# A routed mixture of experts: shared expert ahead of the routed slots, slots gathered by a token list, results added to rows in DRAM

### What does this kernel compute?

```python
x: (4, 512, 512); W1, Wg, W2: (7, 512, 512); Ws1, Wsg, Ws2: (512, 512)
def _expert_ffn(x, w1, wg, w2):
    return silu(x @ w1) * (x @ wg) @ w2
output = _expert_ffn(x, Ws1, Wsg, Ws2)                    # shared expert
p = softmax(x @ gate_w + gate_b)
_, idx = top_k(p + biases, 3)
w = take_along_axis(p, idx); w = w / sum(w)
for e in range(7):                                        # routed experts
    w_e = sum(w * (idx == e), axis=-1)
    output = output + _expert_ffn(x, W1[e], Wg[e], W2[e]) * w_e[..., None]
# caller: x = x + _L1_ffn_ref(_layernorm(x), ...)
```

### Which lines change?

The shared expert leaves the slots. It now runs first, on transposed batches of 512 tokens in 16 blocks of 128 hidden columns, whose product comes out transposed, so that it needs no transposes of its own. Normalising, transposing and logits of the last two batches, and the routing arithmetic, are cut into parts that lie between these blocks. GpSimd no longer moves rows: it scatters 8-byte entries (token, weight) into a list in DRAM, with 48 indirect transfers; the list is read back whole. Each of the 54 slots then gathers its rows from `home` by the list, with an indirect transfer by GpSimd into the single `xs`; ScalarE applies the weight, and GpSimd adds the rows to `total_rows` in DRAM with an accumulating indirect transfer. GpSimd's order is gather(s), add_rows(s-2), gather(s+1), and so on. At the end four transfers copy `total_rows` to the output, DRAM to DRAM. The clearing of `slot_in` with zeros early in the kernel is gone. The diff, cut to its core:

```diff
-HALF = TILES // 2
-ROUTED_SLOTS = TOP_K * TOKENS // P + ROUTED - 1
...
-SLOTS = LAST_HALF + HALF
+SLOTS = TOP_K * TOKENS // P + ROUTED - 1
+BLOCKS = BATCH * KD
...
+            first = 0 if g == 0 else 4 * g - 2
+            found = []
+            for n in range(first, first + (2 if g == 0 else 4)):
+                found.append((2 + n // 5, n % 5) if n < 10 else None)
+            return found + [None] * (4 - len(found))
...
+            step(0, 1, None)
+            step(1, TABLE, TABLE)
+            with engine.Fori(2, SLOTS - 1) as s:
+                step(s, TABLE, TABLE)
+            step(SLOTS - 1, TABLE, TABLE)
+            step(SLOTS, None, TABLE)
...
+            sp.dma_start(slot_list, list_start).then_inc(list_begun, 16)
+            for t in range(TILES):
+                sp.wait_ge(xn_ready, t + 1)
+                sp.dma_start(home[P * t:P * t + P, :], rows[:, t % TPB, :]).then_inc(xn_stored[t % TPB], 16)
+                if t == TILES - 5:
+                    for m in range(3):
+                        sp.wait_ge(first_lo_ready[m], 1)
+                        load_weights(1, m)
+            bases = total_rows[0:TOKENS].rearrange("(b t p) n -> b p t n", b=BATCH, p=P)
             for b in range(BATCH):
...
+                if b == BATCH - 1:
+                    sp.wait_ge(scattered, 16 * TILES * TOP_K)
+                    sp.dma_start(listed[:], slot_list.rearrange("(s p) c -> p s c", p=P)).then_inc(list_loaded, 16)
+                sp.wait_ge(added, TPB * (b + 1))
+                sp.dma_start(bases[b], x_res[:, TPB * b:TPB * b + TPB, :]).then_inc(base_stored, 16)
+                if b == 0:
+                    sp.dma_start(total_rows[TOKENS:TOKENS + P], x_res[:, 0, :]).then_inc(base_stored, 16)
+            with sp.Fori(2, EXPERTS) as n:
+                for m in range(3):
+                    sp.wait_ge(w_lo_ready, n * 3 + (m - 2))
+                    load_weights(n, m)
+            sp.wait_ge(ys_added, 16 * SLOTS)
+            final = out.rearrange("b s n -> (b s) n")
+            for part in range(4):
+                part_rows = slice(part * SEQ, part * SEQ + SEQ)
+                sp.dma_start(final[part_rows], total_rows[part_rows]).then_inc(stored, 16)
+            sp.wait_ge(stored, 16 * 4)
...
+            def row_of(column):
+                return bass.IndirectOffsetOnAxis(ap=column, axis=0)
+            entries = entry[:].rearrange("p t c v -> p (t c) v")
+            pool.wait_ge(list_begun, 16)
+            pool.wait_ge(targets_ready, 1)
+            for i in range(TILES * TOP_K):
+                pool.indirect_dma_start(slot_list, row_of(target_row[:, i:i + 1]), entries[:, i, :], None)\
+                    .then_inc(scattered, 16)
+            pool.wait_ge(list_loaded, 16)
+            pool.tensor_copy(to_row[:], listed[:, :, 0]).then_inc(rows_known, 1)
+            pool.tensor_scalar(listed[:, :, 0], listed[:, :, 0], float(TOKENS - 1), None, ALU.min)\
+                .then_inc(rows_known, 1)
+            pool.wait_ge(rows_known, 2)
+            pool.tensor_copy(from_row[:], listed[:, :, 0]).then_inc(rows_known, 1)
+            pool.wait_ge(rows_known, 3)
+            for i in range(TPB):
+                pool.wait_ge(xn_stored[i], 16 * BATCH)
+            def gather(s):
+                if s:
+                    pool.wait_ge(x_turned, s)
+                pool.indirect_dma_start(xs, None, home, row_of(from_row[:, s:s + 1])).then_inc(xs_loaded, 16)
+            def add_rows(s):
+                pool.wait_ge(ys_ready, s + 1)
+                if s:
+                    pool.wait_ge(ys_added, 16 * s)
+                pool.indirect_dma_start(total_rows, row_of(to_row[:, s:s + 1]), ys, None, compute_op=ALU.add)\
+                    .then_inc(ys_added, 16)
+            gather(0)
+            gather(1)
+            pool.wait_ge(base_stored, 16 * (BATCH + 1))
+            for s in range(2, SLOTS):
+                gather(s)
+                add_rows(s - 2)
+            for s in (SLOTS - 2, SLOTS - 1):
+                add_rows(s)
+            pool.wait_ge(ys_added, 16 * SLOTS)
...
+            for g in range(BLOCKS):
+                parts = turn_parts(g)
+                act.wait_ge(shared_up, 2 * g + 1)
+                act.activation(gated[:], psum[:, UP_BANK, :], ACT.Silu).then_inc(shared_gated, 1)
+                part(parts[0])
+                if g == 3:
+                    act.wait_ge(centred_ready, 1)
+                    act.activation(proba[:], logits[:], ACT.Exp).then_inc(exp_ready, 1)
+                part(parts[1])
+                act.wait_ge(shared_product, g + 1)
+                act.activation(sh_hi[g % 2], product[:], ACT.Copy).then_inc(shared_hi, 1)
+                if g == 1:
+                    normalise(3 * TPB + 2)
+                    normalise(3 * TPB + 3)
+                part(parts[2])
+                part(parts[3])
+                if g == 0:
+                    normalise(3 * TPB)
+                    normalise(3 * TPB + 1)
+                if g >= BLOCKS - 3:
+                    split(1, (g - (BLOCKS - 3),))
...
-                if kind == "routed":
+                if before is not None:
                     act.wait_ge(out_made, s)
...
-                    act.activation(ys[:], psum[:, OUT_BANK, :], ACT.Copy).then_inc(ys_ready, 1)
+                    act.wait_ge(share_ready, s)
+                    if not (isinstance(s, int) and s == 1):
+                        act.wait_ge(ys_added, s * 16 - 16)
+                    act.activation(ys, psum[:, OUT_BANK, :], ACT.Copy, scale=share_now[:, 0:1]).then_inc(ys_ready, 1)
...
+            routing = route()
+            for g in range(BLOCKS):
+                parts = turn_parts(g)
+                part(parts[0])
+                if g >= 3:
+                    next(routing, None)
+                dve.wait_ge(shared_up, 2 * g + 2)
+                dve.wait_ge(shared_gated, g + 1)
+                if g:
+                    dve.wait_ge(shared_lo, g)
+                dve.tensor_tensor(product[:], gated[:], psum[:, GATE_BANK, :], ALU.mult).then_inc(shared_product, 1)
+                part(parts[1])
+                if g >= 3:
+                    next(routing, None)
+                dve.wait_ge(shared_hi, g + 1)
+                dve.tensor_tensor(sh_lo[g % 2], product[:], sh_hi[g % 2].bitcast(F32), ALU.subtract)\
+                   .then_inc(shared_lo, 1)
+                if g == 0:
+                    statistics(3)
+                    make_shift(3)
+                part(parts[2])
+                part(parts[3])
+                if g >= 3:
+                    next(routing, None)
+                if g and g % KD == 0:
+                    b = g // KD - 1
+                    for i, bank in enumerate(SHARED_OUT):
+                        dve.wait_ge(shared_out, TPB * b + i + 1)
+                        t = TPB * b + i
+                        dve.tensor_tensor(x_res[:, t, :], psum[:, bank, :], x_res[:, t, :], ALU.add).then_inc(added, 1)
...
-                if kind in ("first half", "second half"):
...
-                    t = s - 1 if kind == "first half" else s - (LAST_HALF + 1 - HALF)
...
+                if before is not None:
+                    if not (isinstance(s, int) and s == 1):
+                        dve.wait_ge(ys_ready, s - 1)
+                    dve.tensor_copy(share_now[:], listed[:, bass.ds(s - 1, 1), 1]).then_inc(share_ready, 1)
...
+            def up_or_gate(g, m, bank):
+                b, j = divmod(g, KD)
                 for k in range(KD):
...
+                    block_cols = slice(P * j, P * j + P)
+                    ins = three(psum[:, bank, :], (w_hi[:, 0, m, k, block_cols], w_lo[:, 0, m, k, block_cols]),
+                                (gt_hi[b][:, k], gt_lo[b][:, k]), k == 0, k == KD - 1)
+                ins.then_inc(shared_up, 1)
+            def down(g, tiles):
+                b, j = divmod(g, KD)
+                pe.wait_ge(shared_lo, g + 1)
+                if j == 0:
+                    pe.wait_ge(first_lo_ready[2], 1)
+                for i in tiles:
+                    if j == 0 and b:
+                        pe.wait_ge(added, TPB * (b - 1) + i + 1)
+                    cols = slice(P * i, P * i + P)
+                    ins = three(psum[:, SHARED_OUT[i], :], (sh_hi[g % 2][:, cols], sh_lo[g % 2][:, cols]),
+                                (w_hi[:, 0, 2, j], w_lo[:, 0, 2, j]), j == 0, j == KD - 1)
+                    if j == KD - 1:
+                        ins.then_inc(shared_out, 1)
+            for g in range(BLOCKS):
+                parts = turn_parts(g)
+                if g == 0:
+                    pe.wait_ge(first_lo_ready[0], 1)
+                    pe.wait_ge(gt_lo_ready, 2 * TPB)
+                    pe.wait_ge(logits_kept, 2)
+                elif g % KD == 0:
+                    pe.wait_ge(gt_lo_ready, TPB * (g // KD + 1))
+                if g:
+                    pe.wait_ge(shared_gated, g)
+                up_or_gate(g, 0, UP_BANK)
```

(284 more changed lines are left out.)

373 lines of the change are left out of this document (106 added, 267 removed).

### What did one profiled run look like?

The page is one execution under the profiler, slowest core; times in us unless marked ns, Lnnn a source line. Parts: engine busy times, 40 slices in busy tenths (PEclk is TensorE's granted clock), DMA queues, the critical chain, the costliest instruction groups (busy, mean ns, idle before and its releaser), DMA issues. The chain is left out here.

```text
span 2608.7 us, 40258 instructions
## 1 busy us (share of the span) xinstructions
PE 2242.7 (86%) x12222; PEld 1859.3 (71%) x12223; DVE 1461.7 (56%) x3143; ACT 1047.3 (40%) x2344; POOL 340.8 (13%) x462
## 2 busy tenths in 40 slices
PE   5788787499996769999999999998596999999995
PEld 4566565377775758888888888887375887887884
DVE  3645645767764647777777677776633224223345
ACT  3754736144443534444444444443422223233321
POOL 0100100433431300000000000000471000000024
PEclk8889898699998979999999999999697999999998
DMA  5332422300001010100001000000565214124136
GB/s 171 91 87 71 133 65 89 129 1 0 0 1 39 0 37 29 29 18 23 25 28 29 17 24 25 28 17 1 189 245 173 76 56 145 56 67 139 56 113 201
DMA packets 75031, 177.55 MB, mean 68 GB/s; under 512 B 9520, under 2 KB 25904, under 8 KB 71344
## 3 DMA queue, kind: packets, MB, share of 16 engines
q1 hardware_dynamic: 58816, 118.74, 15.0%
q0 software_dynamic: 16112, 57.68, 6.7%
HBM read 102.98 MB, written 49.28 MB: 58 GB/s over the span
## 5 line engine op out<-in xcount | busy, mean ns | idle before, releaser
L2351 PE MATMUL e_psum<-e_w_hi,e_xt_hi 128*128 (+1 forms) x560 | 228.0, 407 | 22.3 <-DVE e_xt_lo L2299 9.5
L2351 PE MATMUL e_psum<-e_w_hi,e_xt_lo 128*128 (+1 forms) x560 | 221.3, 395 | 0.0
L2351 PE MATMUL e_psum<-e_w_lo,e_xt_hi 128*128 (+1 forms) x560 | 221.1, 395 | 0.0
L1510 ACT ACTIVATE d_probs<-d_probs,d_low 128x128 f32<-128x128 f32 (+3 forms) x256 | 142.4, 557 | 95.1 <-DVE d_low L1600 95.0
L1627 DVE SCALAR_TENSOR_TENSOR x_res<-d_psum,d_rinv,x_res 128x512 f32<-128x512 f32 x256 | 173.2, 738 | 2.4 <-PE d_psum L1647 2.4
L366 DVE CUSTOM_DVE_ANT_0 a_masked<-a_psum,a_mask 128x256 f32<-128x256 f32 (+3 forms) x256 | 114.8, 487 | 105.8 <-PE a_psum L478 97.1
L2327 DVE TENSOR_TENSOR e_product<-e_gated,e_psum 128x512 f32<-128x512 f32 x70 | 48.1, 687 | 222.6 <-PE e_psum L2351 220.1
L490 PE MATMUL a_psum<-ident,a_probs 128*128 128x128 f32 x640 | 97.0, 307 | 65.1 <-DVE a_probs_t L381 38.8
L311 ACT ACTIVATE a_probs<-a_masked,a_low 128x256 f32<-128x256 f32 (+3 forms) x256 | 140.4, 561 | 8.6 <-DVE a_low L366 8.6
L1600 DVE CUSTOM_DVE_ANT_0 d_probs<-d_psum,d_mask 128x128 f32<-128x128 f32 (+3 forms) x256 | 116.6, 489 | 48.3 <-PE d_psum L1684 35.9
L1611 DVE TENSOR_TENSOR d_pt_lo<-d_psum,d_pt_hi 128x512 fp32r<-128x512 f32 (+1 forms) x192 | 103.7, 596 | 68.9 <-ACT d_pt_hi L1515 68.9
(11 more groups left out here) (315 smaller groups left out, 6326.1 us busy)
## 6 DMA issues: line engine op xcount, KB each, us to landing
e_raw<-d_weights_dram POOLq DMA_DIRECT2D x27, 1024.0 KB, 7.3
e_xs<-slot_in SPq DMA_DIRECT2D x70, 256.0 KB, 2.7
slot_out<-e_ys SPq DMA_DIRECT2D x54, 256.0 KB, 2.0
slot_in<-zeros SPq DMA_DIRECT2D x4, 3328.0 KB, 15.8
head_raw<-c_heads_dram SPq DMA_DIRECT2D x16, 768.0 KB, 4.2
a_q_stack<-a_qk_hi SPq DMA_DIRECT2D x32, 256.0 KB, 3.7
a_xn<-b_weights_dram SPq DMA_DIRECT2D x8, 1024.0 KB, 7.6
b_raw<-b_weights_dram SPq DMA_DIRECT2D x8, 1024.0 KB, 4.9
```

The lines of the kernel that those rows point to most:

```text
L1510: act.activation(part, part, ACT.Exp, bias=low[:, n.off % 2, i:i + 1], scale=-1.0, accum_out=rowsum[:, n.off % 2, i:i + 1]).then_inc(exp_r ...
L2351: ins = pe.matmul(out, a, c, start=first and i == 0, stop=last and i == 2)
```

### What were the times without the change?

| | before |
|---|---|
| median of 3 runs | 2606.59 us (2601.9 to 2607.28) |
| profiled execution | 2611.12 us, span 2608.7 us |
| TensorE matmul busy | 2242.7 us (86%) |
| VectorE busy | 1461.7 us (56%) |
| GpSimd busy | 340.8 us (13%) |
| one PSUM copy of 128x512 on ScalarE (`e_xt_hi`) | 599 ns |
| 232 transposes of slot rows (L2399, four to a slot), from 2010 us on | 34.9 us busy |
| matmuls of the experts (L2351), one (mean) | 395 to 422 ns, overlapped |

### What happened to the run time?

Run time went up by 3.0%.

| | before | after |
|---|---|---|
| median | 2604.24 us | 2681.55 us (2681.3 to 2682.74) |
| ratio | | 1.0303 (95% interval 1.029 to 1.0317) |
| span of the profiled execution | 2608.7 us | 2679.2 us |
| mean granted clock of TensorE | 0.938 | 0.937 |

The kernel is 3% slower. First the stretch that answers to the earlier trace rows, in the windows view of the kernel after.

What follows compares the result with a forecast made beforehand. The prediction took GpSimd's add-and-gather chain to bound the routed loop: a start near 2035 us, 54 steps of 11 us ending near 2630, and 30 us for the last add and copy gave 2660 us, between 2595 and 2735.

Steps and rivals of the forecast that it cites:

- GpSimd's order makes a chain longer than TensorE's step: Routed loop: add_rows(s-2) waits for this step's sum and gather(s+1) queues behind it, 10.5 us against TensorE's 9.26.
- The step of 10.5 us: Routed loop: transposes 0.6 us, down 2.79, ScalarE's copy 0.75, add issue 1.25, gather issue 1.25 and landing 3.86.
- The chain is one around a single buffer: Routed loop: GpSimd's order of adds and gathers was said to form a chain around one buffer, 10.5 us a step.
- The add's bytes ahead of the gather cost some 0.5 us more: Routed loop: the add moves its 256 KB ahead of the gather on the same queue, so 10.5 us was taken as 11.
- 11 us a step: Routed loop: the step length taken for 54 steps, which were to end near 2630 us.
- Reading the list takes 25 us, at most 46: Before the routed loop: 6,912 pieces of 8 bytes, 432 per engine; at 0.11 us each at most 46 us, 25 taken.
- The routed loop starts near 2035 us: Start of the routed loop: list complete at about 1990 us, then its reading and a gather.
- The shared blocks, forecast from 1860 to about 2000 us: Ahead of the routed loop: shared blocks at 36/44 of a step each, plus 20 us for the parts between them.
- The last add and the output copy bring 30 us: End of the kernel: the last add and the 4 MB copy, the copy about 20 us, bring 30 us more.
- the 2570 us named for a step without the wait: Whole kernel, strongest rival: step stays at 9.26 us, time about 2570 us; chance of faster by over 0.2% was 0.18.
- a gather that lands within 2.6 us of its issue: Routed loop: the rival's condition for a 9.26 us step; chance of faster by over 0.2% was 0.18.

### Why was the prediction right?

**The main cause is the order of GpSimd's transfers.** The add of slot s-2 waits for TensorE's sum at the end of a step, and the gather of slot s+1, whose buffer has been free since the middle of that step, stood behind it. With the gather put ahead of the add, and nothing else changed, the kernel took 2556.36 us in place of 2681.55, and a slot 9.49 us in place of 11.69. A second buffer with the old order gave next to nothing (2675.25 us, its runs 2672.67 to 2683.78).

- *GpSimd's order makes a chain longer than TensorE's step.* Right. The step of 10.5 us was put together from the kernel before; an undisturbed step measured 11.2 us, against TensorE's own 9.13 with the order mended. Four pieces were priced too low, by 1.7 us together. The add's issue was priced like a plain indirect transfer's, 1.25 us with the gap behind it, and took 1.59 + 0.30 us. Down with the pause ahead of it took 3.44 us for 2.79, ScalarE's copy with its signals 1.08 for 0.75, the transposes 0.71 for 0.6. The gather was priced too high by 1.0 us, 5.1 for a measured 4.06: its issue was counted twice, since the landing of 3.86 us taken from the kernel before already runs from the start of the issue (both stand at 2542.66 us in that trace).
- *The chain is one around a single buffer.* Half wrong. The queue behind the add closes the chain, not the buffer: two buffers left a slot at 11.76 us.
- *The add's bytes ahead of the gather cost some 0.5 us more.* The delay was there, but the bytes did not make it. Behind the accumulating add the gather landed in a median of 4.1 us; behind a plain write of the same rows it landed in 3.3, about as fast as in the order with the gather first (3.4). So the accumulation delayed it, by 0.8 us. With the plain write, which leaves out the sum, and the old order, a slot fell to 10.15 us and the kernel to 2593.37 us, by that delay, the shorter issue and the clock together. Yet the accumulation is not a cost by itself: with the order mended, leaving it out changed 2556.36 us into 2556.05.
- *11 us a step.* Too small: 11.69. The first four steps, in which the splitting of weights stands in the chain, took 12.4 us each, which is 0.1 us a step over the loop; most of what lies above 11.2 us is the clock. A down is the group of 12 matmuls behind the transposes. Of 48 downs that the chain of the routed loop shows as one piece, 36 took 3.0 us and 12 took 4.6. In the stretch of one of the slow ones the granted clock was 0.76, part of it at the lower level of 1.2 GHz, against 1.00 in the stretch ahead; 12/48 x 1.6 = 0.4 us a step, 21 us over the loop. Ahead of each of these 48 downs TensorE had waited for a gather, 0.8 to 1.9 us. With the order mended it waited for no gather in the loop, no down took 4.6 us, and the granted clock was 1.00 from 2100 to 2500 us, where it had been 0.96. In the kernel before, from 2000 us on, the only two downs of 4.6 us stood behind waits of 1.45 and 1.53 us for a load. That the waits bring the clock down is what these traces point to; no run changed the waits alone. The Trainium skill, page "TensorE: Matmul & The Clock Gate", section "HAM oscillation", tells of loops in which waits for transfers between groups of matmuls make the clock fall again and again; the trace agrees in kind, in a quarter of the steps and with waits shorter than in its example.
- *Reading the list takes 25 us, at most 46.* Wrong by far: 5.79 us. The mean time of a 2 KB packet, 0.11 us of an engine, is no measure for pieces of 8 bytes: 432 pieces to an engine in 5.79 us are 0.013 us each, an estimate that takes them as evenly shared out. The list itself was complete at 2000.1 us, not at 1990: the last scatter was issued at 1993.9 us and landed 6.18 us later.
- *The routed loop starts near 2035 us.* It started at 2015.4 us, 20 us earlier. The forecast's own terms, a list complete at 1990 us, 25 us to read it and 5.1 for a gather, add up to 2020 and not to 2035; the other 15 us had no source. Against the forecast the list was complete 10 us later, was read 19 us faster, and from there to the first transposes passed 9.5 us where 20 had been left. The shared blocks, forecast from 1860 to about 2000 us, ran from 1855.9 to 2005.2 us, and from 1950 on, while GpSimd scattered, they kept TensorE busy 50.00 of 50 us, so the routing was hidden; what stayed open was 10.17 us of waiting for the list and the first gather. All that lies ahead of the routed loop gained 33 us over the kernel before, and the gain is kept in the mended order, whose loop starts at 2010.6 us.
- *The last add and the output copy bring 30 us.* About right: 18.6 us from the issue of the copies to the end, for 20, and a last add of some 5 us ahead of them, for 10.

The time came out 22 us above the 2660 us forecast, and that it came so near was partly luck, as two misses stood against each other: the start came 20 us too early, and the steps took 37 us too much (54 x 0.69). That the kernel would be slower, and that GpSimd's order would make it so, was not luck. The expected benefit was there all along: the mended order gives 2556.36 us, 1.6% under the kernel before, near the 2570 us named for a step without the wait. It is reached in another way than the one named, a gather that lands within 2.6 us of its issue: in the mended order the gather still took 3.4 us, but was issued earlier.

### What carries over to other kernels?

GpSimd issued its transfers in the order of the program: in the step shown it sat idle 8.39 us for the add's rows, and issued the gather 0.30 us behind the add, though the gather's buffer had long been free. In such a queue, put the transfer whose condition is met first ahead of the one that waits for the end of the step, and follow the chain from the wait to the next iteration before adding buffers: here exchanging two calls was worth 125 us (2556.36 for 2681.55) and a second buffer next to nothing (2675.25). The read behind an accumulating write paid for the write's issue and landing; with the read ahead, the accumulation cost nothing that was measured (2556.36 us with it, 2556.05 without). The Trainium skill, page "DMA: Bandwidth & Descriptors", section "SWDGE vs HWDGE vs iDMA", puts accumulating transfers on GpSimd alone; here both the add and the gather were issued there (1.59 and 0.98 us), and no run tried another engine; their order is what was changed.

### What did the runs show that was not expected?

- An accumulating indirect transfer of 128 rows of 2 KB occupied GpSimd 1.59 us and landed in 4.7 to 4.8 us; the same transfer as a plain write took 0.99 us and 2.7 us. A gather behind the accumulating one landed 0.8 us later than behind the plain one (4.1 for 3.3). With the gather first, gathers and accumulating adds together held 31.3% of the DMA engines' time for 24.94 MB, gathers and plain writes 17.1% for 24.91 MB.
- In a loop with a wait of 0.8 to 1.9 us in each step, the 12 matmuls behind the wait took 4.6 us in place of 3.0 in a quarter of the steps, and the granted clock was 0.96; with the waits gone it was 1.00.
- A read of 6,912 pieces of 8 bytes landed in 5.79 us.
